# A new order of TensorE's work per query tile in full attention

**Profiler page.** How to read it: one execution, slowest core, us unless ns; L and a number is a source line. 1 busy time by engine, 2 the same in 40 slices (tenths; PEclk the granted TensorE clock), 3 DMA queues, 4 the chain that set the end, 5 groups by cost and what they waited for, 6 DMA issues and landing times. The chain is left out here.

```text
span 2651.8 us, 43342 instructions
## 1 busy us (share of the span) xinstructions
PE 2166.1 (82%) x15460; PEld 888.6 (34%) x15460; DVE 2011.2 (76%) x5042; ACT 1448.3 (55%) x1990; POOL 537.4 (20%) x813
## 2 busy tenths in 40 slices
PE   6395487686486899999999978749999999999696
PEld 2274254565254112122222136531222222221375
DVE  7734695433685899999999935469999999998443
ACT  3042254232254177777777753321777777778443
POOL 5175222065111000000000015520000000000165
PEclk8598599788698599999999988965999999999788
DMA  2212550212650501101011021204011011010212
GB/s 63 90 49 63 89 106 3 90 43 70 95 100 2 131 13 26 26 13 26 19 20 25 2 70 38 73 6 128 14 25 25 13 25 25 13 25 2 70 43 84
DMA packets 93860, 122.40 MB, mean 46 GB/s; under 512 B 20651, under 2 KB 72049, under 8 KB 93649
## 3 DMA queue, kind: packets, MB, share of 16 engines
q1 hardware_dynamic: 82000, 98.27, 17.0%
q0 software_dynamic: 11648, 21.36, 2.9%
HBM read 76.73 MB, written 40.83 MB: 44 GB/s over the span
## 5 line engine op out<-in xcount | busy, mean ns | idle before, releaser
L1146 DVE TENSOR_REDUCE pair_mx<-ps 128x1 f32<-128x512 f32 x2048 | 1270.9, 683 | 20.3 <-PE ps L989 15.9
L1118 ACT ACTIVATE prob<-ps 128x1024 f32<-128x1024 f32 x1024 | 990.1, 1021 | 249.3 <-PE ps L1024 247.6
L989 PE MATMUL ps<-k_stack,q_stack 48*128 48x512 bf16 x2048 | 643.2, 405 | 54.6 <-DVE pair_mx L1146 7.0
L1038 PE MATMUL ps<-prob,v_head 128*32 128x512 f32 x4096 | 547.3, 606 | 1.3 <-ACT prob L1118 1.0
L989 PEld LDWEIGHTS ps<-k_stack,q_stack 48*128 48x128 bf16 x2048 | 148.6, 93 | 901.7 <-DVE pair_mx L1146 842.1
L1024 PE MATMUL ps<-q_stack,k_stack 51*128 51x512 bf16 x2048 | 438.4, 383 | 8.7 <-ACT prob L1118 5.3
L2004 DVE TENSOR_TENSOR hid<-silu,ps 128x256 f32<-128x256 f32 (+1 forms) x190 | 87.9, 463 | 247.7 <-PE ps L1857 164.7
L1493 DVE CUSTOM_DVE_ANT_0 ps<-ps,mask 128x256 f32<-128x256 f32 (+2 forms) x512 | 179.8, 419 | 46.5 <-PE ps L1299 44.2
L1169 POOL CAST shift<-rowmax 128x16 bf16<-128x16 f32 x32 | 6.3, 196 | 991.1 <-DVE rowmax L1150 991.1
L1857 PE MATMUL ps<-weight_raw,block 128*128 x632 | 192.4, 428 | 0.0
L2092 POOL DMA_INDIRECT rows_in<-h_rows,gather_ids x158 | 153.2, 970 | 153.4 <-DVE scatter_ids L1981 106.5
(11 more groups left out here) (229 smaller groups left out, 2155.1 us busy)
## 6 DMA issues: line engine op xcount, KB each, us to landing
k_stack<-image_dram SPq DMA_DIRECT2D x96, 192.0 KB, 4.4
q_stack<-image_dram SPq DMA_DIRECT2D x88, 192.0 KB, 4.5
arena<-e_rows SPq DMA_DIRECT2D x32, 256.0 KB, 4.8
image_dram<-parts SPq DMA_DIRECT2D x30, 192.0 KB, 5.3
image_dram<-parts SPq DMA_DIRECT2D x4, 1440.0 KB, 12.2
image_dram<-parts SPq DMA_DIRECT2D x30, 128.0 KB, 4.9
image_dram<-parts SPq DMA_DIRECT2D x4, 960.0 KB, 13.9
weight_raw<-in_L_ffn_Wg_dram SPq DMA_DIRECT2D x6, 528.0 KB, 5.0
```

Source lines behind the costliest of these rows:

```text
L989: nc.tensor.matmul(max_bank(n), rows_of(c.q_stack, b, g, ROWS, slice(t * P, (t + 1) * P)), rows_of(c.k_stack, b, g, ROWS, slice(k * CHUNK, ...
L1038: ins = nc.tensor.matmul(out, c.v_head[:, e % 2, kb, :], unit, start=(kb == 0), stop=(kb == TILES - 1), skip_group_check=True)
L1118: nc.scalar.activation(c.prob[:, u % P_UNITS, :], c.ps[:, 2 * (u % 2) * CHUNK:2 * (u % 2) * CHUNK + UNIT], ACT.Exp, scale=scale).then_inc( ...
L1146: nc.vector.reduce_max(mx[:, w:w + 1], max_bank(n), AX.X).then_inc(max_taken.sem, 1)
```

**Timings so far.**

| what | value |
| --- | --- |
| median of three runs | 2659.62 us (2659.59 to 2662.21) |
| the profiled execution: its own time | 2653.64 us |
| the profiled execution: its span | 2651.8 us |
| TensorE matmuls (PE) busy | 2166.1 us, 82% |
| VectorE (DVE) busy | 2011.2 us, 76% |
| ScalarE (ACT) busy | 1448.3 us, 55% |
| row maximum reductions (L1146), both stages | 1270.9 us, 2048 of 683 ns |
| exponentials (L1118), both stages | 990.1 us, 1024 of 1021 ns |
| maximum scores (L989) | 643.2 us, 2048 of 405 ns |
| weighed sums (L1038) | 547.3 us, 4096 of 606 ns |
| scores for the exponentials (L1024) | 438.4 us, 2048 of 383 ns |

**Reference program.**

```python
h = rmsnorm(X, norm1_w)
q = (h @ wq).reshape(B, S, N_HEADS, D_HEAD)
k = (h @ wk).reshape(B, S, N_HEADS, D_HEAD)
v = (h @ wv).reshape(B, S, N_HEADS, D_HEAD)
scores = jnp.einsum('bshd,bthd->bhst', q, k) * scale
attn = jax.nn.softmax(scores, axis=-1)
ctx = jnp.einsum('bhst,bthd->bshd', attn, v).reshape(B, S, d)
X = X + ctx @ wo
```

**Change tried.** Only constants of the order are changed. The two exponential units of a key block now both come behind the same maximum score, w = 17 + 4k of the next head (they came behind 14 + 4k and 15 + 4k); its weighed sum comes behind w = 23 + 4k (it was 20 + 4k). Within a tile of four maximum scores (0 to 3) the order was: 0, weighed sum, 1, 2, exponential unit, 3, exponential unit. It becomes: 0, 1, two exponential units, 2, 3, weighed sum. A head's output is turned ahead of score 28 instead of 24.

```diff
-    LAG = 14
-    PV_LAG = 6
+    EXP_AT = 17
+    PV_AT = 23
     SHIFT_UNIT = 28
...
-    TURN_AT = 24
+    TURN_AT = 28
...
     def exp_due(u):
 
-        return LAG + u // 2 * CHUNKS + u % 2
+        return EXP_AT + u // 2 * CHUNKS
 
     def pv_due(kb):
 
-        return LAG + kb * CHUNKS + PV_LAG
+        return PV_AT + kb * CHUNKS
```

**After the run.** New time over old: 1.0026, so close to no change.

The changed kernel takes 2665.61 us, median of 21 runs (2661.53 to 2670.61), against 2658.06 us of the kernel before, also of 21 runs (2654.17 to 2665.0). The ratio is 1.0026, 95% interval 1.0019 to 1.0033: slower by 6.9 us of 2658, with 5.1 to 8.8 inside the interval (7.55 us between the two medians). The profiled execution took 2662.87 us, with a span of 2661.0 us.

A forecast was written before the change was run, and what follows sets the result against it. The prediction took VectorE's maximum chain to set the pace of the two full-attention stages, with tiles staying at 2.48 us. Turn +3.4, start -2.8 and tail +3.1 us summed to +3.7 us: 2663 us, range 2642 to 2675.

The forecast's parts named there:

- The tile keeps its pace: Full-attention stages: a bank-bound maximum score, weighed sum and next score form a loop of 1.89 us; a tile stays at 2.48 us.
- The turn: Turn directly behind the weighed sum: VectorE starves about 0.3 us where it lost about 0.2; +3.4 us for 28 turns.
- The tail: End of the maxima: ScalarE's pair from 1518.21 can start only near 1519.8; +1.5 us twice, +3.1 us.
- The start: Start of a stage: exponential units three scores later hide VectorE's 1.40 us wait for the first shift; -2.8 us in two stages.
- The other side: Fourth score beside the third, weighed sum earlier: 0.09 us vanish for some 450 tiles, 40 us less, about 2620 us; faster 0.25.

**Why the prediction was right, and which term was wrong.**

The forecast was 3.7 us slower, at 2663 us, the sum of a loss at the turn (3.4), a loss at the end of a stage (3.1) and a gain at its start (2.8). The kernel came out 6.9 us slower (ratio 1.0026), at 2665.6 us. The direction held, and so did the mechanism of the steady part; one term of the sum was wrong and one was small. Of the three outcomes, a time within 0.2% had been called the likeliest (0.43) and "slower", which came, had 0.32.

**Main cause.** The loss has two parts that have nothing to do with grouping the exponential units. The turn of a finished head was moved directly behind the weighed sum: each of 28 heads (14 in each of the two full-attention stages) got 0.16 us longer, 4.4 us in all. The turn is the transposition of a head's output on TensorE, and the weighed sum the product of the exponentials with V. And the exponentials come later relative to the maxima: each stage's tail, from its last row maximum to its last reciprocal, is 1.67 us longer, 3.3 us in all. Together with a small gain at the start, 0.6 us, they make the 7.2 us by which the two stages grew. Moving only the turn behind the exponential units brought the head from 40.71 back to 40.54 us and the kernel to 2659.6 us, 0.9999 of the kernel before; moving only the turn behind a weighed sum in the old order brought the head from 40.55 to 40.71 us, with the same 0.27 us of VectorE's waiting ahead of the reciprocal. The old order with everything four scores later lengthened the tail from 40.19 to 42.08 us. The new order with everything four scores earlier than in the change, and the turn behind the exponential units, had heads of 40.55 us and tails of 39.94.

**The tile keeps its pace: right.** The prediction said that a tile of four maxima stays at 2.48 us because a loop sets it: a maximum score waits for its bank (one of three PSUM buffers that VectorE's reductions free in turn), the weighed sum behind it holds TensorE, and only then comes the next score. The tile took 2.48 to 2.49 us in both orders. In both, three of four reductions start 0.60 us after their predecessor and the one behind the weighed sum 0.68 or 0.69. With 14 of 16 weighed sums of a head cut to half their columns (which leaves out part of the result), the head fell from 40.71 to 39.19 us, and the reductions stayed late only behind the two whole sums and the turn. What TensorE saved through the new overlap, 16.8 us of its busy time, came back as idle time, because the tile did not wait for it.

**The turn: right in kind, too small.** Put at 0.12 us per head, it measured 0.16, so 4.4 us for 3.4.

**The tail: right.** Put at 3.1 us for both stages, it measured 3.3. The tail is ScalarE's chain, at some 0.9 us per exponential. The prediction said which pair of exponentials would slip behind the last maxima; in the kernel before it began 1.70 us ahead of the last row maximum, in the changed kernel 0.02 us ahead. The old order four scores later begins 40 exponentials behind the last row maximum where the kernel before begins 38, and its tail is 1.89 us longer.

**The start: wrong, and this is the step that failed.** The prediction read 1.40 us of VectorE's waiting, ahead of the reduction at 925.44 us of the kernel before, as the wait for the first shift (the row maxima that the first exponential unit of a head needs), and let it vanish: 2.8 us of gain in two stages, where 0.6 us were measured. It is another wait. Timeline of the kernel before:

```profile
919.32 0.61 PE L1024 MATMUL ps<-q_stack,k_stack 51*128 51x512 bf16 x2 [0.71 <-DMA q_stack<-shift_rows]
...
920.37 3.68 DVE L1146 TENSOR_REDUCE pair_mx<-ps 128x1 f32<-128x512 f32 x6 [0.63 <-PE ps L989]
...
922.93 1.94 PE L1038 MATMUL ps<-prob,v_head 128*32 128x512 f32 x8
924.80 0.61 PE L989 MATMUL ps<-k_stack,q_stack 48*128 48x512 bf16 x2
```

The wait for the shift is the 0.63 us ahead of 920.37. The 1.40 us ahead of 925.44 stand behind the first weighed sum, which takes 1.94 us where later ones take 1.07. TensorE is still slow there: its granted clock, a share of 2.4 GHz, is 0.50 from 910 to 920 us, the lower level of 1.2 GHz, and 0.71 in the mean of 920 to 930 us. The change did remove the wait for the shift, but its own first weighed sum is as slow (1.93 us, 1.28 us of waiting), and the clock rose later: 0.51 between 920 and 930 us, where the kernel before had 0.71, so the second sum took 1.58 us and cost another 0.65 us. The first two heads gained 0.09 us in one stage and 0.48 in the other. Of the 3.5 us by which the sum was too low, 2.2 are this term, 1.0 the turn and 0.2 the tail.

**The other side.** The prediction named an earlier weighed sum beside the fourth score, which would have saved some 40 us. It did not happen: in both orders the sum starts 0.31 or 0.32 us behind a score that waited for its bank.

**What stays open.** With the new order kept, everything four scores earlier and the turn behind the exponentials, the stages came within 0.7 and 0.9 us of those of the kernel before, but the kernel timed 1.0023 (1.0011 to 1.0034) of it, 5.3 us by the medians. With only the turn moved in the old order, the stages grew by 4.2 us and the medians of the timed runs by 11.8. So the timed runs carry several microseconds that the stages do not hold, and it is in part luck that the change's 6.9 timed microseconds and the 7.2 of its stages agree so closely. The mean granted clock was 0.887 over the runs of the changed kernel and of the new order four scores earlier, and between 0.888 and 0.890 over the runs of the kernel before that were timed beside the other kernels; whether a lower clock in some executions is the cause, no trace here shows.

**What to carry to other kernels.**

When a reduction drains a few buffers that one in-order engine fills, look for the longest piece of that engine's work between a fill that waits for a buffer and the next fill; moving other pieces around it only turns busy time into idle time. Never line up two long pieces behind such a fill, here the weighed sum of 1.0 us and the turn of 0.66 us. A later start of the second engine's work is paid in full at the end of the stage (the pair began 1.68 us later relative to the last row maximum, the tail grew by 1.67), so lag should be as short as the first hand-over allows; and before a wait is claimed as a gain, check which instruction stands right ahead of it.

**What the runs showed of the hardware.**

- Two of the four side-by-side fp32 matmuls of a weighed sum take 1.05 us, all four 1.07 us: splitting such a group doubled its cost and made the kernel 10% slower.
- With the weighed sums shortened, TensorE's granted clock fell five times in the steady heads to its lower level (0.50 between 1430 and 1435 us), though none of its pauses there is longer than 0.5 us. One such fall cost a head 2.1 us (41.28 for 39.19), all five 10 us. The kernel gained 27 us against the kernel before, at a mean clock of 0.875 to 0.879 for 0.888 to 0.890. The traces of the kernel before and of the changed kernel have no fall there.
- The loss of 0.09 us per tile shows in no idle time, since successive reductions (0.68 us long, 0.60 apart) overlap by 0.08 us in the trace; it shows only in the spacing of their starts.
